# Record scatters in bunches of four or five, each with a semaphore of its own

**Profiler page.** One profiled execution on the slowest core, in us unless ns is written; L12 is line 12 of the kernel. 1 busy time (PEld: TensorE's weight loads), 2 busy tenths in 40 slices (PEclk: granted clock), 3 DMA queues, 4 the chain that ended last, 5 costly groups with the idle time before them and its releaser, 6 DMA issues. The chain is left out here.

```text
span 9396.0 us, 116831 instructions
## 1 busy us (share of the span) xinstructions
PE 5295.9 (56%) x22154; PEld 3880.6 (41%) x22155; DVE 3686.4 (39%) x14368; ACT 1978.8 (21%) x4706; POOL 4687.3 (50%) x5589
## 2 busy tenths in 40 slices
PE   0431176777777777886054461089444444444589
PEld 0320154555555555554043350078333333333367
DVE  6340154444444455556143240046333333333355
ACT  6110043333333333333021120023000000000034
POOL 3476501655555555554725426600566666666600
PEclk9765577888888888887577685599777777777789
DMA  2100000333333333332000000000233333333300
GB/s 77 30 4 3 5 1 21 90 86 85 84 85 82 78 83 80 80 78 78 3 1 3 2 19 5 5 7 1 71 90 91 92 91 91 90 91 91 92 27 18
DMA packets 505061, 495.27 MB, mean 53 GB/s; under 512 B 374732, under 2 KB 401877, under 8 KB 504149
## 3 DMA queue, kind: packets, MB, share of 16 engines
q0 software_dynamic: 200192, 432.72, 16.7%
q1 hardware_dynamic: 154712, 33.52, 2.0%
q10 hardware_dynamic: 150013, 27.32, 1.7%
HBM read 462.90 MB, written 30.23 MB: 52 GB/s over the span
## 5 line engine op out<-in xcount | busy, mean ns | idle before, releaser
L1794 POOL DMA_INDIRECT XN<-table,XN x3128 | 2979.4, 952 | 990.8 <-issue 935.0
L557 POOL DMA_INDIRECT records<-slot_rec,slot_pos x1564 | 1531.3, 979 | 599.3 <-issue 599.3
L2098 PE MATMUL gcn_psE<-XN,gcn_pE 128*125 x3520 | 1120.3, 482 | 1218.8 <-DVE gcn_pE L2114 900.2
L75 POOL TENSOR_TENSOR cell<-cell 1x1 int32<-1x1 int32 x874 | 162.5, 186 | 2657.6 <-DMA XN<-records 972.3
L2098 PEld LDWEIGHTS gcn_psE<-XN,gcn_pE 128*125 128x125 f32 x3520 | 825.0, 243 | 1514.1 <-issue 1354.0
L1923 PE MATMUL gat_psE<-XN,gat_pE 128*125 x3520 | 1042.8, 447 | 267.2 <-issue 180.1
L1923 PEld LDWEIGHTS gat_psE<-XN,gat_pE 128*125 128x125 f32 x3520 | 737.9, 221 | 410.7 <-issue 292.5
L2126 DVE TENSOR_TENSOR X<-X,gcn_psE 125x256 f32 x440 | 184.2, 419 | 1542.6 <-remote 1072.8
L1907 PE MATMUL gat_psS<-XN,gat_kTs 25*125 25x512 f32 x880 | 575.1, 737 | 172.9 <-ACT XN L1952 152.8
L2114 DVE TENSOR_SCALAR gcn_pE<-iota_n,gcn_lk,gcn_rec 128x125 f32<-128x125 f32 x1760 | 499.5, 362 | 16.0
L2180 ACT ACT_TABLE_LOAD x1 | 1.3, 1283 | 2345.7 <-PEq L117 2345.7
(11 more groups left out here) (453 smaller groups left out, 8517.2 us busy)
## 6 DMA issues: line engine op xcount, KB each, us to landing
XN<-table,XN POOLq DMA_INDIRECT x3128
records<-slot_rec,slot_pos POOLq DMA_INDIRECT x1564
XN<-records SPq DMA_DIRECT2D x782, 6.0 KB
gat_rec<-records ACTq DMA_DIRECT2D x440, 6.0 KB
gcn_rec<-records ACTq DMA_DIRECT2D x440, 6.0 KB
table<-XN ACTq DMA_DIRECT2D x5, 1250.0 KB
table<-room ACTq DMA_DIRECT2D x25, 250.0 KB
out_x<-X SPq DMA_DIRECT2D x25, 250.0 KB
```

The lines of the kernel that those rows point to most:

```text
L557: pool.indirect_dma_start(out=rec_d[1], out_offset=bass.IndirectOffsetOnAxis(ap=slot_pos[:, h, j:j + 1], axis=0), in_=slot_rec[:, h, j, :] ...
L1794: pool.indirect_dma_start(out=rows_t[:, s, j, :], out_offset=None, in_=table, in_offset=bass.IndirectOffsetOnAxis(ap=rec_g[:, s, j, 1:2].b ...
L2098: last = pe.matmul(psE[d][0:B, 0:D], pE[:, d, j, :], rows_t[:, slot_of(g), j, :].rearrange("p a w -> p (a w)"), start=(j == 0), stop=(j == ...
```

**Old kernel.**

- median of 3 runs: 9414.57 us
- the profiled execution's own time: 9397.64 us
- its span: 9396.0 us
- record scatters on GpSimd: 1564, 1531.3 us busy, 979 ns each, 599.3 us idle ahead of them
- start of the last scatter: 6116.9 us
- busy of the span, PE / DVE / ACT / POOL: 56% / 39% / 21% / 50%

**Task.**

```python
xn = _layernorm(x)
# layer 0: attention over edges src -> dst, softmax per dst; then linear attention
x = x + _L0_gnn_ref(xn, src, dst, ...) + _L0_mix_ref(xn[None], ...)[0]
x = x + _L0_ffn_ref(_layernorm(x)[None], ...)[0]
xn = _layernorm(x)
# layer 1: out[src] += (xn @ W)[dst] * edge_weight, then + b
x = x + _L1_gnn_ref(xn, edge_weight, W, b, src, dst) + _L1_mix_ref(xn[None], ...)[0]
x = x + _L1_ffn_ref(_layernorm(x)[None], ...)[0]
```

**Modification.** Each half slot's 17 scatters are issued in four bunches (4, 4, 4, 5), and each bunch of each half has its own semaphore (eight in place of two). Ahead of a bunch GpSimd waits for the landing of the last but one and runs the small add, so four adds per half slot in place of one. The number of scatters, their data and order stay. SyncE waits for all four semaphores of a half before it loads it again.

```diff
-SLOT = 17
+BUNCH = (4, 4, 4, 5)
+SLOT = sum(BUNCH)
...
-        sent = [pool_dma_sem(f"sent{h}") for h in range(2)]
+        sent = [[pool_dma_sem(f"sent{h}_{b}") for b in range(len(BUNCH))] for h in range(2)]
...
-                        if not (isinstance(i, int) and self.at + first == 0):
-                            sp.wait_ge(sent[h], i * (16 * SLOT) + 8 * (self.at + first * 2 * SLOT))
+                        before = self.at // (2 * SLOT) + first
+                        if before:
+                            for b, n in enumerate(BUNCH):
+                                sp.wait_ge(sent[h][b], i * (16 * n) + 16 * n * before)
...
+                before = self.at // (2 * SLOT)
+                assert before or self.turns == 1
+
+                def bunch(i, h, b):
+                    if b == 0:
+                        pool.wait_ge(self.filled[h], i * 32 + 32)
+                    if b >= 2:
+                        pool.wait_ge(sent[h][b - 2], i * (16 * BUNCH[b - 2]) + 16 * BUNCH[b - 2] * (before + 1))
+                    elif h:
+                        pool.wait_ge(sent[0][b + 2], i * (16 * BUNCH[b + 2]) + 16 * BUNCH[b + 2] * (before + 1))
+                    elif before:
+                        pool.wait_ge(sent[1][b + 2], i * (16 * BUNCH[b + 2]) + 16 * BUNCH[b + 2] * before)
+                    settle(pool, cell[0:1, 0:1], self.settled, i * 8 + h * 4 + b)
+                    first = sum(BUNCH[:b])
+                    for j in range(first, first + BUNCH[b]):
+                        pool.indirect_dma_start(
+                            out=rec_d[1], out_offset=bass.IndirectOffsetOnAxis(ap=slot_pos[:, h, j:j + 1], axis=0),
+                            in_=slot_rec[:, h, j, :], in_offset=None).then_inc(sent[h][b], 16)
+
                 with loop(pool, self.turns) as i:
                     for h in range(2):
-                        pool.wait_ge(self.filled[h], i * 32 + 32)
-                        settle(pool, cell[0:1, 0:1], self.settled, i * 2 + h)
-                        for j in range(SLOT):
-                            pool.indirect_dma_start(
-                                out=rec_d[1], out_offset=bass.IndirectOffsetOnAxis(ap=slot_pos[:, h, j:j + 1], axis=0),
-                                in_=slot_rec[:, h, j, :], in_offset=None).then_inc(sent[h], 16)
+                        for b in range(len(BUNCH)):
+                            bunch(i, h, b)
                 for h in range(2):
-                    pool.wait_ge(sent[h], 8 * (self.at + 2 * SLOT * self.turns))
+                    for b, n in enumerate(BUNCH):
+                        pool.wait_ge(sent[h][b], 16 * n * (before + self.turns))
```

**Estimate beforehand.** The prediction took GpSimd's scatters to bound the slow stretches: 159 more starts at 0.90 us, 143 us, less a little given back and perhaps cheaper starts, taken as 95 us more, giving 9510 us. Range 9385 to 9620 us.

**After the run.** New time over old: 0.9971, so close to no change.

| | before | after |
|---|---|---|
| median | 9415.06 us (24 runs) | 9392.51 us (24 runs) |
| ratio to before | | 0.9971, 95% interval 0.9961 to 0.9980 |
| the profiled execution's own time | 9397.64 us | 9385.7 us |
| its span | 9396.0 us | 9383.8 us |
| start of the last record scatter | 6116.9 us | 6110.6 us |

The kernel became 0.29% faster, 22.55 us by the medians. The forecast was 9510 us. The times of single executions spread by some 55 us in each column, so a few us between the two profiled ones prove nothing by themselves.

The account below looks back on a forecast made before the run.

Parts of the forecast that it names:

- the cap of nine scatters under way hardly ever binds: At half-slot reloads in the attention stages: at most one or two scatters under way, so no backlog to remove.
- the added starts lengthen GpSimd's time by 95 us net: In the slow stretches: 159 more bunch starts cost 143 us, less a little given back; 95 us taken.
- slow stretches: Some 560 to 1130, 5100 to 5310 and 5565 to 6117 us, about 1330 us, where scatters seem to hold everything up.
- The price: Cost of each added bunch start on GpSimd: scatters begin 2.16 us apart instead of 1.26, 0.90 us more.
- The give-back: What other engines do during added starts returns a little of 143 us; starts without a reload wait may be cheaper.
- GpSimd's time is on the path: In both layers' attention stages: slow stretches end when the layer's scatters end, so GpSimd's time there counts.
- the other engines gain a little meanwhile: During added starts in the slow stretches, other engines' work gives back a little of the 143 us.
- The strongest way to the other side: Small gaps or slower pace halve the slow stretches: about 8900 us; chance of faster by over 0.5% was 0.27.

**Why the prediction was right and wrong.**

The main cause of the measured outcome, 9392.51 us against 9415.06 (ratio 0.9971, 0.9961 to 0.9980): the change's waits for landings hardly ever hold GpSimd (2.9 us in 368 starts), and what acts is the three more starts per half slot. They lengthen GpSimd's runs of scatters by next to nothing on balance (1562.2 to 1568.7 us) and leave tiny pauses in which the other engines get a little further. With the waits taken out and the starts left in, the kernel takes 9390.36 us, the same. Pauses of 0.36 us are too short to end the stretches in which TensorE is busy 11 to 21 of 100 us, so these stay.

**That the cap of nine scatters under way hardly ever binds: right.** It was read from a reload that waits for all 17 scatters of a half slot and starts 1.06 us after GpSimd went on to the next half. In the trace after, waits put down to landings come to 2.9 us in all. With a wait for the last bunch instead, the landing took 1.29 us after the end of a bunch's last scatter, while a bunch of four takes some 5 us to issue. The Trainium skill, Perfetto Trace Analysis, section DMA Instruction — SWDGE (GPSIMD), says that the profile's bar of such a DMA ends when its descriptors are written and not when the data has landed. The trace agrees: the wait went on for 1.29 us behind the end of the bar. So landings were rightly read from who waits for them, and not from the 0.96 us bars.

**That the added starts lengthen GpSimd's time by 95 us net (0.90 us each, 143 us in all, less a little that comes back): this is the step that failed.** The three runs of scatters that hold the slow stretches grew by 6.5 us together, 1562.2 to 1568.7. Two of its terms were mis-sized. The price: at the 198 places of the added starts the pauses grew from 71.5 to 159.6 us, 0.44 us each (0.36 in place of 0.30 us in the usual case, over 0.40 at 65 of them). The 0.90 us came from one start of a half slot in a slow stretch. Its add ran 0.02 us behind the scatter before it, without waiting for the reload, and the trace names no cause for the 0.99 us behind the add. It was typical of such starts (their pause in the first layer's slow run has a median of 1.15 us), but not of the added ones. The give-back: it was taken for a little and was nearly all. The other gaps fell from 336.5 to 275.4 us and the pauses at the starts of half slots from 55.3 to 29.9. Before, 297 gaps of the first and the last run were stretched over 0.35 us, after 28: the stream had slack, and the starts took its place. That the 88 us of added pauses come close to the 95 us booked is luck: the price was put at twice what it is, and what comes back far too low.

**That GpSimd's time is on the path, as the slow stretches end with the scatters: true only while the slowness itself stays.** They end there because the scatters cause them: with the scatters and their loads left out, TensorE is busy 77.89 of the 100 us from 700 to 800. And a longer stream can be far cheaper. With a real stop at every bunch the first layer's last scatter starts at 1295.2 us in place of 1130.6, and the kernel takes 8507.48 us, some 908 less.

**That the other engines gain a little meanwhile: right in kind, but it turned the sign.** With GpSimd's time nearly unchanged on balance, this gain is the whole result. From 5600 to 6100 us TensorE ran 251 matmuls in place of 180, and the profiled span ended 12.2 us earlier.

**The strongest way to the other side (small gaps or a slower pace let the other engines run, 8900 us): the right mechanism at the wrong size.** Pauses do it, but 0.36 us is too short. Pauses of about 1.8 us by GpSimd's own adds, with no wait for any landing, take the kernel to 8448.04 us; stops of about 2.0 us for the landing every 8 or 9 scatters take it to 8177.86 us, with the same bound of nine as in the change. The bound on the number under way is not the cause: with at most five under way, but no stops, the kernel takes 9258.62 us. The slower pace isn't either: from 860 to 960 us GpSimd issues 68 scatters both in the kernel before and in the one that stops every 8 or 9, and TensorE is busy 13.79 us in the one and 77.00 in the other.

**The range** (9385 to 9620 us) did hold 9392.51 us, at its very edge, and that is luck: a rise of 95 us was forecast and the time fell by 22.55. A time within 0.5% of before had the smallest chance of the three, 0.18.

What stays open is what the stream of scatters takes from the others, and whether it is the pause in issuing or the empty queue that gives it back: in every run with a pause long enough to help (1.8 us and more), all scatters had also landed within it. Open too is why the stream does no such harm at first: from 459 to 540 us it runs as well, and TensorE is busy 58.14 of 81 us. In the slow stretches all engines are late in the same manner, also those that move no data at that moment. One reading is the supply of instructions. The Trainium skill, Runtime: NRT & Kernel Launch, section Instruction fetch mechanics, says that each engine's instruction memory is refilled in blocks of 16 KiB over a DMA queue of its own, and that this is mostly hidden. The page of the profile agrees on the size for one queue of the kind "instruction" (q8 moved 1.06 MB in 65 packets, 16 KB each), while the other (q14) moved 0.65 MB in 79 packets, 8 KB each. The trace speaks against late refills: these are all the queues that moved anything in the kernel before from 600 to 850 us, where TensorE is busy 28.84 of 250 us, and no instruction queue is among them:

```profile
q0 software_dynamic: 5856, 0.29, 2.2%
q1 hardware_dynamic: 3168, 0.38, 1.2%
```

No run changed the supply of instructions, so this is read from one trace and not tested.

**What to carry to other kernels.**

A cap on transfers under way does something only if it makes the issuer wait: compare the landing time with the time that the next bunches take to issue, and look for the wait in the trace. When one engine's unbroken stream of indirect DMAs slows all others, try real pauses (here about 2 us every 8 or 9 scatters took off an eighth of the kernel's time), and test the pause by itself, with idle work in place of the wait. The price of a start is not to be taken from one row: take the mean over all starts of that kind, and ask whether the stream has slack (stretched gaps) out of which the price will be paid.

**What the runs showed of the hardware that was not expected.**

In a slow stretch the engines seem to start their instructions on a common beat. This is the timeline of the kernel before, all engines, for a few microseconds:

```profile
887.07 0.18 PEld L605 LDWEIGHTS a_bank<-ident,XN 125*128 125x128 f32 x1 [2.62 <-issue]
887.29 0.96 POOL L557 DMA_INDIRECT records<-slot_rec,slot_pos  x1 [0.44 <-issue]
888.47 0.37 PE L605 MATMUL a_bank<-ident,XN 125*128 125x125 f32 x1 [2.43 <-issue]
...
889.87 0.18 PEld L605 LDWEIGHTS a_bank<-ident,XN 125*128 125x128 f32 x1 [2.62 <-issue]
890.09 0.98 POOL L557 DMA_INDIRECT records<-slot_rec,slot_pos  x1 [1.40 <-issue]
891.27 0.37 PE L605 MATMUL a_bank<-ident,XN 125*128 125x125 f32 x1 [2.43 <-issue]
891.49 0.96 POOL L557 DMA_INDIRECT records<-slot_rec,slot_pos  x1 [0.42 <-issue]
```

TensorE waits for nothing that the profile knows ("issue"), yet it starts one instruction every 1.40 us (887.07, 888.47, 889.87, 891.27), and GpSimd's scatters are 1.40 or 2.80 us apart. These late single starts are not even the larger part of the loss. Between 575 and 1100 us TensorE stands still five times, for 39 to 67 us each and 298.9 us in all, always ahead of the same line's matmuls (TensorE's waits, us in total, times, longest):

```profile
PE a_bank L745 <- issue: 166.6, 3, 66.1
PE a_bank L745 <- ACT room L866: 132.3, 2, 66.8
```

Two of these are put down to ScalarE, which was late itself. SyncE is late too: its two loads, one behind the other in the program, start 3.76 us apart at 889.57 us, and 0.51 us apart in the run with stops every 8 or 9 scatters.

In the first layer the state begins some 100 us after the run of scatters (459 us), lasts over 500 us, and ends within some 10 us of the last scatter; with pauses of about 2 us it is in none of the windows of the first layer that were read. In the run with stops every 8 or 9 scatters TensorE is busy 77.00 of 100 us, while GpSimd is as busy as in the slow stretch of the kernel before, 68.72 against 65.13 of 100 us, and the DMA share is the same 0.03. Neither busy share shows what is wrong; the same engines at the same shares run over five times apart.
